# A recommender tower on one core: table transfers over all partitions, ids by a product, rounding ahead of copies, groups between pair products, two batches of 256

## The chip, the cores and the metric

The kernel runs on one of the eight cores of a Trainium2 chip. The metric is the device time of one execution in microseconds (us), the median of several. TensorE (PE) multiplies, VectorE (DVE) and ScalarE (ACT) do elementwise work, GpSimd (POOL) issues the gathers, SyncE (SP) issues nearly all other transfers; 16 DMA engines carry them.

## The reference

For each of 512 samples, 26 embedding rows of 128 numbers are looked up and joined with the dense features to 27 vectors. All 351 pairwise dot products, the dense features twice, and three layers follow.

```python
e = jnp.stack([tbl_0[ids[:, 0]], ..., tbl_25[ids[:, 25]]], axis=1)         # (512, 26, 128)
combined = jnp.concatenate([dense[:, None, :], e], axis=1)                  # (512, 27, 128)
interactions = jnp.einsum('bfd,bgd->bfg', combined, combined)
z = jnp.concatenate([dense, interactions[:, iu, ju]], axis=1)               # iu, ju: a < b
h = jnp.concatenate([z, dense], axis=1)                                     # (512, 607)
h = jnp.maximum(h @ W_top1 + b_top1, 0.0)                                   # 607 x 512
h = jnp.maximum(h @ W_top2 + b_top2, 0.0)                                   # 512 x 256
y = h @ W_top3                                                              # 256 x 1
```

One table has 125,000 rows, the others 12,500, 1,250 or 1,000. All is float32.

## The kernel before

The batch is cut into four quarters of 128 samples (t = 0 to 3). The embeddings end up transposed in `e_t` (128 numbers on the partitions; sample, vector), by two ways.

**Units (one-hot).** Twelve small tables are read whole, in seven units of one or two tables (UNITS): unit 0 has one table of 1,000 rows, units 1 to 4 two of 1,000, unit 5 two of 1,250, unit 6 one of 1,250. A table of 1,000 (1,250) rows lies on 125 partitions (KR) in 8 (10) steps of 128 columns. For each step VectorE compares the ids, which a broadcast transfer has put on all partitions, with the row number of each partition (L278), which gives a one-hot matrix; TensorE multiplies the table's step with it and adds up over the steps in a PSUM bank (L494, L498). Exactness comes from splitting each table: ScalarE casts it to the reduced float32r (`table_hi`, L334), VectorE subtracts that from the table (`table_lo`, L260), and both parts are multiplied. `table`, `table_hi` and `table_lo` have two places, one for even and one for odd units; one-hot matrices are a ring of four, ids a ring of three, PSUM sums two pairs of banks. When a unit's sums are complete ScalarE copies them to `e_t` (keep_unit, L340).

**Gathers.** The other 14 tables are gathered row by row by GpSimd, 56 indirect DMAs (L243), a quarter after the other, in groups of 4, 4, 4 and 2. TensorE transposes a group into a PSUM bank (transpose_group, L409), and a copy puts it into `e_t` (keep_group; ScalarE's L346 for quarters 0 and 1, VectorE's L284 for 2 and 3). The list BEFORE_UNIT says which groups TensorE takes ahead of each unit.

**Pair products.** For each quarter 32 samples x 4 go through TensorE as 64 products of 108 columns in 8 PSUM banks, three banks turning round (L431); ScalarE and VectorE copy every other bank into `gs` (keep_products, L355, L293), which shares its space with the tables. SP writes a quarter to DRAM (L219) and reads it back with the pairs on the partitions (`z`, L223, L227).

**Top layers** (L454 to L478) run over two batches, quarters 0 to 2 (384 samples) and quarter 3 (128).

Each engine runs its own list in order, and semaphores join them. SP's list (L184 to L229), per unit: wait for a place for the ids, ids transfer, wait until the tables of the unit two before are cast and subtracted, two transfers per table (112 partitions and 13). Behind unit 6 come the weights, then the folding. ScalarE's list per unit k: copies of the groups before unit k, keep_unit(k-1), cast of unit k+1. VectorE's list: the one-hot steps of unit k, with the subtraction of the first table of unit k+1 ahead of the third step from the end and that of the second ahead of the last.

## Time and profile before

| | us |
|---|---|
| median of 3 runs (129.69 to 131.78) | 130.4 |
| the profiled execution | 131.14 |
| its span in the profile | 129.3 |

| engine | busy us | share of the span |
|---|---|---|
| TensorE products | 109.7 | 85% |
| VectorE | 70.4 | 54% |
| GpSimd | 61.0 | 47% |
| ScalarE | 37.3 | 29% |

The profiled execution took 1.84 us more than its span, which lies around the first and last instruction. The traffic is 17.77 MB. In rows below, "L494" is line 494 of the kernel before; "125x512" is partitions x elements; PEclk is TensorE's granted clock as a share of 2.4 GHz; "[1.84 <-DMA ...]" is the engine's idle time ahead of the instruction and what ended it.

### The profile page before, as it was taken

What the parts mean: (1) busy time and instruction counts of PE and PEld (TensorE: products, weight loads), DVE (VectorE), ACT (ScalarE), POOL (GpSimd) and SP (SyncE); (2) the same over time, 40 slices, a digit from 0 to 9 for tenths busy, and PEclk for the clock granted to TensorE, in tenths of its full rate; (3) what the DMA queues carried; (4) which work ended last, traced back from release to release, by engine and by line L of the source; (5) the groups of instructions that cost most, each with busy time, mean ns of one, the idle gap of its engine ahead of it and who ended that gap; (6) DMA issues with size and microseconds to landing.
All of it is one profiled execution on the core that took longest, in us unless ns stands there. A gap on an engine that the chain in (4) does not pass through costs nothing.

```text
span 129.3 us, 1642 instructions
## 1 busy us (share of the span) xinstructions
PE 109.7 (85%) x620; PEld 86.4 (67%) x620; DVE 70.4 (54%) x106; ACT 37.3 (29%) x59; POOL 61.0 (47%) x64
## 2 busy tenths in 40 slices
PE   0095069999989989889999799997988999999993
PEld 0062037778758768658888699987968965554691
DVE  0360378698798796997979264444363311010121
ACT  3120331364706508309004133331311311101211
POOL 3877788787878887977877875000000000000000
PEclk9999855599999999999999999999999999999999
DMA  2999999999999999999521112213333202200000
GB/s 61 242 269 233 283 243 241 255 236 211 251 224 253 230 204 218 252 255 221 140 61 47 53 48 61 78 43 75 96 77 101 56 29 89 56 0 0 0 5 0
DMA packets 9025, 17.77 MB, mean 137 GB/s; under 512 B 4664, under 2 KB 4666, under 8 KB 9016
## 3 DMA queue, kind: packets, MB, share of 16 engines
q1 hardware_dynamic: 7220, 13.98, 43.6%
q0 software_dynamic: 1792, 3.67, 12.6%
q8 instruction: 5, 0.08, 0.3%
q14 instruction: 4, 0.03, 0.1%
q10 hardware_dynamic: 4, 0.00, 0.0%
HBM read 16.15 MB, written 1.50 MB: 137 GB/s over the span
## 4 chain that ended last, share of the span: by engine, by line
PE 62%; DVE 10%; DMA 9%; issue 8%; ACT 7%; SPq 3%; ACTq 0%
PE ps L431 19%; PE ps L494 11%; PE ps L498 10%; DMA space<-in_tbl 9%; PE ps L456 8%; PE ps L469 5%; DVE one_hot L278 4%; DVE table_lo L260 3%; PE ps L409 3%; ACT table_hi L334 3%; PE ps L454 3%; ACT e_t L340 2%; DVE e_t L284 2%; SPq L201 1%; ACT e_t L346 1%
## 5 line engine op out<-in xcount | busy, mean ns | idle before, releaser
L243 POOL DMA_INDIRECT rows<-in_tbl,idx x56 | 60.2, 1075 | 17.9 <-issue 16.8
L494 PE MATMUL ps<-one_hot,table_hi 125*128 125x512 f32 x102 | 44.8, 439 | 14.4 <-DVE one_hot L278 7.7
L498 PE MATMUL ps<-one_hot,table_lo 125*128 125x512 f32 x102 | 43.2, 424 | 0.0
L278 DVE TENSOR_SCALAR one_hot<-space,row_no 125x1024 fp32r<-125x1024 int32 (+1 forms) x60 | 38.4, 685 | 6.3 <-DMA space<-in_oh_ids 3.8
L494 PEld LDWEIGHTS ps<-one_hot,table_hi 125*128 125x128 f32 x102 | 21.1, 207 | 22.8 <-DVE one_hot L278 12.1
L431 PE MATMUL ps<-e_t 128*108 128x108 f32 x256 | 25.1, 259 | 1.7 <-DVE e_t L284 1.7
L431 PEld LDWEIGHTS ps<-e_t 128*108 128x108 f32 x256 | 24.7, 175 | 2.2 <-DVE e_t L284 2.2
L498 PEld LDWEIGHTS ps<-one_hot,table_lo 125*128 125x128 f32 x102 | 21.1, 207 | 4.5 <-DVE table_lo L260 0.4
L260 DVE TENSOR_TENSOR table_lo<-space,table_hi 125x1024 fp32r<-125x1024 f32 (+2 forms) x13 | 15.6, 1198 | 11.4 <-ACT table_hi L334 11.4
L334 ACT CAST table_hi<-space 125x1024 fp32r<-125x1024 f32 (+2 forms) x13 | 13.6, 1043 | 17.7 <-DMA space<-in_tbl 17.7
L293 DVE COPY space<-ps 108x432 f32<-108x432 f32 x16 | 9.7, 608 | 15.6 <-PE ps L431 15.6
L355 ACT COPY space<-ps 108x432 f32<-108x432 f32 x16 | 8.3, 519 | 22.2 <-PE ps L431 22.2
L456 PE MATMUL ps<-z,w 117*128 117x384 f32 (+1 forms) x48 | 11.7, 380 | 0.0
L346 ACT COPY e_t<-ps 128x512 f32<-128x512 f32 (+1 forms) x8 | 4.0, 536 | 23.1 <-PE ps L409 23.1
L456 PEld LDWEIGHTS ps<-z,w 117*128 117x128 f32 x48 | 7.5, 190 | 3.2
L300 DVE TENSOR_SCALAR h<-ps,b 128x384 f32<-128x384 f32 (+1 forms) x4 | 1.9, 484 | 13.5 <-PE ps L456 13.5
L409 PE MATMUL ps<-ident,rows 128*128 128x128 f32 x56 | 8.0, 274 | 1.2 <-issue 0.7
L340 ACT COPY e_t<-ps 128x512 f32<-128x512 f32 x12 | 6.6, 603 | 6.2 <-PE ps L498 6.2
L409 PEld LDWEIGHTS ps<-ident,rows 128*128 128x128 f32 x56 | 6.4, 141 | 2.7 <-issue 2.0
L469 PE MATMUL ps<-h,w 128*128 128x384 f32 (+1 forms) x32 | 7.3, 380 | 0.0
L469 PEld LDWEIGHTS ps<-h,w 128*128 128x128 f32 x32 | 4.9, 191 | 2.1
L284 DVE COPY e_t<-ps 128x512 f32<-128x512 f32 (+1 forms) x8 | 4.7, 617 | 2.7 <-PE ps L409 2.7
(23 smaller groups left out, 19.7 us busy)
## 6 DMA issues: line engine op xcount, KB each, us to landing
space<-in_tbl SPq DMA_DIRECT2D x8, 448.0 KB
space<-in_oh_ids SPq DMA_DIRECT2D x5, 512.0 KB, 8.3
space<-in_tbl SPq DMA_DIRECT2D x3, 560.0 KB
fold<-space SPq DMA_DIRECT2D x16, 91.1 KB
rows<-in_tbl,idx POOLq DMA_INDIRECT x56, 7.0
w<-in_w SPq DMA_DIRECT2D x1, 702.0 KB
z<-fold SPq DMA_DIRECT2D x4, 156.0 KB
space<-in_oh_ids SPq DMA_DIRECT2D x2, 256.0 KB, 5.2
```

The costliest lines, as they stand in the source:

```text
L243: nc.gpsimd.indirect_dma_start(out=rows[:, t, n, :], out_offset=None, in_=tables[f], in_offset=bass.IndirectOffsetOnAxis(ap=idx[:, t, f:f ...
L260: nc.vector.tensor_tensor(table_lo[0:KR, k % 2, i, c0:c1], table[0:KR, k % 2, i, c0:c1], table_hi[0:KR, k % 2, i, c0:c1].bitcast(fp32), AL ...
L278: nc.vector.tensor_scalar(one_hot[0:KR, n % OH_RING, 0:n_ids], ids_all[0:KR, k % IDS_RING, 0:n_ids], row_no[0:KR, by, c:c + 1], None, ALU. ...
L293: nc.vector.tensor_copy(gs[0:S * F, t % 2, :, :, S * j:S * (j + 1)], gram_bank(i).rearrange("p (b g s) -> p s g b", s=S, g=F)).then_inc(gs ...
L334: nc.scalar.copy(table_hi[0:KR, k % 2, i, c0:c1], table[0:KR, k % 2, i, c0:c1]).then_inc(hi_ready, 1)
L340: nc.scalar.copy(e_t[:, :, 1 + TABLE0[k] + i, :], bank[:, 2 * (k % 2) + i, :].rearrange("p (g s) -> p g s", s=S)).then_inc(table_kept, 1)
L409: last = nc.tensor.transpose(group_bank(n)[:, i, :], rows[:, t, 4 * q + i, :], ident[:])
L431: last = nc.tensor.matmul(gram_bank(i)[:, g * S * F:(g + 1) * S * F], both, both, start=True, stop=True)
L456: last = nc.tensor.matmul(top_bank(b, n), w1[0:ZP, c, n_cols], z[0:ZP, t0:t1, :, c, :], start=False, stop=c == SLOTS - 1)
L469: last = nc.tensor.matmul(top_bank(b, 4 + m), w2[:, n, m * P:(m + 1) * P], h1[:, n, top_part(b)], start=n == 0, stop=n == N1 - 1)
L494: nc.tensor.matmul(bank[:, 2 * (k % 2) + i, :], table_hi[0:KR, k % 2, i, rows_c], picked, start=c == 0, stop=False)
L498: last = nc.tensor.matmul(bank[:, 2 * (k % 2) + i, :], table_lo[0:KR, k % 2, i, rows_c], picked, start=False, stop=c == CHUNKS[k] - 1)
```

## The change

- Tables of 1,000 rows now use all 128 partitions: the first 896 rows as 7 consecutive rows a partition, and the last 128 rows of the table, one a partition, as the eighth step (1,250 rows: 9 and one more). Rows that would be counted twice get the row number -1 in that last step. Each table thus comes by one large transfer and one of 128 rows of 512 bytes; unit 0's large one is cut in two.
- The ids of unit 0 come as one row of 2 KB. TensorE multiplies them with a row of ones into a PSUM bank, and ScalarE copies the bank to where the broadcast used to put them.
- SP asks for a unit's tables ahead of its ids. The transfer of idx is issued by ScalarE. The weights wait until the copies of unit 4 are done.
- Cast and subtraction go in halves, first halves of both tables and then second halves. ScalarE casts unit k+1 before it copies unit k-1 and the groups. Unit 1's subtractions stand among unit 1's own steps; for later units they stand one each ahead of the last three steps of the unit before, and the fourth behind them.
- ScalarE keeps all groups. Two groups stand ahead of each of units 2 to 6, one behind unit 6, and the other five between banks of the pair products (AFTER_BANK). Four banks turn round instead of three.
- The top layers run over two batches of 256.

```diff
-KR = 125
+CHUNKS = [-(-ROWS[unit[0]] // P) for unit in UNITS]
+SIZES = [(8, 1000), (10, 1250)]
-TOP = [(0, 3), (3, 4)]
-BEFORE_UNIT = [[], [], [(0, 0), (0, 1)], [(0, 2), (0, 3)], [(1, 0)], [(1, 1), (1, 2)], [(1, 3)]]
+TOP = [(0, 2), (2, 4)]
+BEFORE_UNIT = [[], [], [(0, 0), (0, 1)], [(0, 2), (0, 3)], [(1, 0), (1, 1)], [(1, 2), (1, 3)], [(2, 0), (2, 1)]]
+AFTER_UNITS = [(2, 2)]
+AFTER_BANK = {(0, 2): (2, 3), (1, 2): (3, 0), (1, 6): (3, 1), (2, 4): (3, 2), (2, 6): (3, 3)}
-        GRAM_BANKS = 3
+        GRAM_BANKS = 4
+        def half(k, h):
+            n = CHUNKS[k] // 2 * D
+            return slice(h * n, (h + 1) * n)
+        def rounded(k, i, h):
+            return 2 * TABLE0[k] + h * len(UNITS[k]) + i + 1
@@ block.sync
-            sp.dma_start(idx[:], idx_dram).then_inc(idx_in, 16)
+            sp.dma_start(ids0_i[:], oh_ids[:, 0:BATCH]).then_inc(ids0_in, 16)
             for k, unit in enumerate(UNITS):
+                if k >= 2:
+                    sp.wait_ge(hi_ready, 2 * TABLE0[k - 1])
+                    sp.wait_ge(lo_ready, 2 * TABLE0[k - 1])
+                for i, f in enumerate(unit):
+                    last = (CHUNKS[k] - 1) * D
+                    first = half(0, 0).stop if k == 0 else last
+                    src = tables[f][0:P * (CHUNKS[k] - 1), :].rearrange("(p c) d -> p (c d)", p=P)
+                    sp.dma_start(table[:, k % 2, i, 0:first], src[:, 0:first]).then_inc(table_in[k % 2][i][0], 16)
+                    if k == 0:
+                        sp.dma_start(table[:, 0, i, first:last], src[:, first:last]).then_inc(table_in[0][i][1], 16)
+                    sp.dma_start(table[:, k % 2, i, last:last + D], tables[f][ROWS[f] - P:ROWS[f], :]
+                                 ).then_inc(table_in[k % 2][i][1], 16)
                 if k >= IDS_RING:
                     sp.wait_ge(one_hot_ready, CHUNK0[k - IDS_RING + 1])
-                sp.dma_start(ids_all[:, k % IDS_RING, 0:n_ids], ...)
-                if k >= 2:
-                    last = len(UNITS[k - 2]) - 1
-                    sp.wait_ge(hi_ready, rounded(k - 2, last, CHUNKS[k - 2] - 1))
-                    sp.wait_ge(lo_ready, rounded(k - 2, last, CHUNKS[k - 2] - 1))
-                for i, f in enumerate(unit):
-                    ...
+                if k >= 1:
+                    to, from_ = ids_of(k)
+                    sp.dma_start(to, from_).then_inc(ids_in[k % IDS_RING], 16)
                 if k == 1:
                     sp.dma_start(dense[:], dense_t).then_inc(dense_in, 16)
+            sp.wait_ge(table_kept, TABLE0[5])
             sp.dma_start(wd[:], wd_dram).then_inc(wd_in, 16)
@@ block.gpsimd
+            pool.wait_ge(row_no_ready, 2)
+            for j, (c, n) in enumerate(SIZES):
+                nc.gpsimd.affine_select(out=row_no[:, j, c - 1:c], in_=row_no[:, j, c - 1:c], compare_op=ALU.is_ge,
+                                        fill=-1.0, base=n - P * c, pattern=[[0, 1]], channel_multiplier=1
+                                        ).then_inc(numbers_cut, 1)
             pool.wait_ge(idx_in, 16)
@@ block.vector
+            nc.vector.memset(ones[:].bitcast(fp32), 1.0).then_inc(ids0_ready, 1)
+            dve.wait_ge(ids0_in, 16)
+            nc.vector.tensor_copy(ids0[:], ids0_i[:]).then_inc(ids0_ready, 1)
+            dve.wait_ge(numbers_cut, 2)
             for k, unit in enumerate(UNITS):
+                next_halves = []
+                if 1 <= k < len(UNITS) - 1:
+                    next_halves = [(i, h) for h in range(2) for i in range(len(UNITS[k + 1]))]
                 for c in range(CHUNKS[k]):
+                    if k == 0 and c in (2, 4):
+                        table_rest(0, 0, c // 2 - 1)
+                    if k == 1 and c < 3:
+                        for i, h in [[(0, 0), (1, 0)], [(0, 1)], [(1, 1)]][c]:
+                            table_rest(1, i, h)
+                    if c >= CHUNKS[k] - 3:
+                        for i, h in next_halves[c - CHUNKS[k] + 3:][:1]:
+                            table_rest(k + 1, i, h)
                     ...
+                for i, h in next_halves[3:]:
+                    table_rest(k + 1, i, h)
-            keep_group(2, 0)
             dve.wait_ge(wd_in, 16)
             nc.vector.tensor_tensor(wd[:, 0, :], wd[:, 0, :], wd[:, 1, :], ALU.add).then_inc(wd_ready, 1)
-            keep_products(0)
-            ...
+            for t in range(NT):
+                keep_products(t)
@@ block.scalar
+                    if (t, j) in AFTER_BANK:
+                        keep_group(*AFTER_BANK[t, j])
+            act.dma_start(idx[:], idx_dram).then_inc(idx_in, 16)
+            act.wait_ge(ids0_spread, 1)
+            nc.scalar.copy(ids_all[:, 0, 0:BATCH], bank[:, 7, :]).then_inc(ids0_kept, 1)
             round_unit(0)
-            round_unit(1)
             for k in range(len(UNITS)):
+                if k + 1 < len(UNITS):
+                    round_unit(k + 1)
+                if k >= 1:
+                    keep_unit(k - 1)
                 for t, q in BEFORE_UNIT[k]:
                     keep_group(t, q)
-                if k >= 1:
-                    keep_unit(k - 1)
-                    if k + 1 < len(UNITS):
-                        round_unit(k + 1)
                 ...
@@ block.tensor
+                    if (t, j) in AFTER_BANK:
+                        transpose_group(*AFTER_BANK[t, j])
+            pe.wait_ge(ids0_ready, 2)
+            nc.tensor.matmul(bank[:, 7, :], ones[:], ids0[:], start=True, stop=True).then_inc(ids0_spread, 1)
             pe.wait_ge(ident_ready, 1)
             ...
-            transpose_group(2, 0)
-            products(0)
-            ...
+            for t, q in AFTER_UNITS:
+                transpose_group(t, q)
+            for t in range(NT):
+                products(t)
```

## Rows read from the trace of the kernel before

**Rows 1.** Chain of waits, in order of time: start us, us, what.
```profile
24.48 0.43 PE ps L498
...
57.72 0.88 PE ps L409 x8
...
72.32 0.23 PE ps L498
...
73.90 6.08 PE ps L431 x64
...
97.58 6.33 PE ps L431 x64
...
120.98 0.42 PE ps L454 x2
...
127.50 0.26 ACT y L368
```

**Rows 2.** Busy time by stage; at the end PEclk, DMA share, GB/s.
```profile
0.00:8.00 8.00, 1.33 (x3) 0.89 (x4) 2.97 (x8) 2.52 (x3) 5.11 (x12) 1.00 0.66 170
8.00:16.00 8.00, 3.51 (x9) 2.20 (x7) 1.78 (x3) 1.04 (x1) 5.88 (x7) 0.94 1.04 265
16.00:24.00 8.00, 6.65 (x15) 4.73 (x16) 6.13 (x10) 2.09 (x3) 6.46 (x6) 0.50 1.04 245
24.00:32.00 8.00, 8.00 (x38) 6.47 (x37) 7.12 (x9) 3.97 (x6) 6.06 (x7) 0.92 1.02 230
...
48.00:56.00 8.00, 7.47 (x34) 5.55 (x32) 6.92 (x9) 3.99 (x5) 6.47 (x6) 1.00 1.03 237
```

**Rows 3.** Timeline of ScalarE, casts: start us, us, instruction, wait before it.
```profile
16.67 1.04 ACT L334 CAST table_hi<-space 125x1024 fp32r<-125x1024 f32 x1 [1.84 <-DMA space<-in_tbl]
...
34.25 1.05 ACT L334 CAST table_hi<-space 125x1024 fp32r<-125x1024 f32 x1 [0.50 <-DMA space<-in_tbl]
...
42.94 1.05 ACT L334 CAST table_hi<-space 125x1024 fp32r<-125x1024 f32 x1 [0.25 <-DMA space<-in_tbl]
...
52.51 1.27 ACT L334 CAST table_hi<-space 125x1280 fp32r<-125x1280 f32 x1 [0.94 <-DMA space<-in_tbl]
```

**Rows 4.** DMA issues: what, count, KB each, median us to landing.
```profile
space<-in_tbl SPq DMA_DIRECT2D x8, 448.0 KB
space<-in_oh_ids SPq DMA_DIRECT2D x5, 512.0 KB, 8.3
...
space<-in_tbl SPq DMA_DIRECT2D x8, 52.0 KB
```

**Rows 5.** Timeline of SP's queue: the first table of unit 4.
```profile
29.49 0.38 SPq L201 DMA_DIRECT2D space<-in_tbl  x1
```

**Rows 6.** DMA queues: packets, MB, share of the 16 engines' span.
```profile
q0 software_dynamic: 1792, 3.67, 12.6%
```

**Rows 7.** Timeline of GpSimd: the first, the 36th and the last gather.
```profile
2.83 1.10 POOL L243 DMA_INDIRECT rows<-in_tbl,idx  x1 [1.18 <-DMA idx<-in_idx]
...
50.29 1.05 POOL L243 DMA_INDIRECT rows<-in_tbl,idx  x1 [0.30 <-issue]
...
78.84 0.94 POOL L243 DMA_INDIRECT rows<-in_tbl,idx  x1 [0.30 <-issue]
```

**Rows 8.** Groups by shape: count, busy us, mean ns, idle before.
```profile
L278 DVE TENSOR_SCALAR one_hot<-space,row_no 125x1024 fp32r<-125x1024 int32 x42 | 29.8, 760 | 1.7 <-PE ps L498 1.7
...
L260 DVE TENSOR_TENSOR table_lo<-space,table_hi 125x1024 fp32r<-125x1024 f32 x8 | 9.7, 1219 | 10.1 <-ACT table_hi L334 10.1
...
L340 ACT COPY e_t<-ps 128x512 f32<-128x512 f32 x12 | 6.6, 603 | 6.2 <-PE ps L498 6.2
...
L260 DVE TENSOR_TENSOR table_lo<-space,table_hi 125x512 fp32r<-125x512 f32 x2 | 1.4, 690 | 0.2 <-ACT table_hi L334 0.2
```

**Rows 9.** Timeline of SP's queue: folding of the last quarter.
```profile
104.64 3.27 SPq L219 DMA_DIRECT2D fold<-space  x4
...
110.04 1.26 SPq L227 DMA_DIRECT2D z<-fold  x3
```

More of the change, by code:

```diff
@@ L25 @@
 NQ = len(GROUPS)
-KR = 125
 CMAX = 10
-CHUNKS = [ROWS[unit[0]] // KR for unit in UNITS]
+CHUNKS = [-(-ROWS[unit[0]] // P) for unit in UNITS]
+SIZES = [(8, 1000), (10, 1250)]
 CHUNK0 = [sum(CHUNKS[:k]) for k in range(len(UNITS) + 1)]
@@ L130, in dlrm_tower @@
         transposed = sem("transposed")
-        kept_act = sem("kept_act")
-        kept_dve = sem("kept_dve")
+        kept = sem("kept")
         gram_done = sem("gram_done")
@@ L198, in _ @@
-                for i, f in enumerate(unit):
-                    src = tables[f].rearrange("(p c) d -> p (c d)", p=KR)
-                    for h, (c0, c1) in enumerate(parts(k)):
-                        sp.dma_start(table[0:112, k % 2, i, c0:c1], src[0:112, c0:c1]
-                                     ).then_inc(table_in[k % 2][i][h], 16)
-                        sp.dma_start(table[112:KR, k % 2, i, c0:c1], src[112:KR, c0:c1]
-                                     ).then_inc(table_in[k % 2][i][h], 16)
+                if k >= 1:
+                    to, from_ = ids_of(k)
+                    sp.dma_start(to, from_).then_inc(ids_in[k % IDS_RING], 16)
@@ L255, in table_rest @@
+            dve.wait_ge(numbers_cut, 2)
             def table_rest(k, i, h):
[L256 to L257 removed]
+                cols = half(k, h)
+                dve.wait_ge(hi_ready, rounded(k, i, h))
                 if k >= 2:
                     dve.wait_ge(one_hot_used, CHUNK0[k - 1])
[L260 to L262 removed]
+                nc.vector.tensor_tensor(table_lo[:, k % 2, i, cols], table[:, k % 2, i, cols],
+                                        table_hi[:, k % 2, i, cols].bitcast(fp32), ALU.subtract).then_inc(lo_ready, 1)
@@ L326, in round_unit @@
             def round_unit(k):
-                for i in range(len(UNITS[k])):
-                    for h, (c0, c1) in enumerate(parts(k)):
-                        before = len([j for j in range(k) if j % 2 == k % 2 and i < len(UNITS[j]) and h < len(parts(j))])
-                        act.wait_ge(table_in[k % 2][i][h], 32 * (before + 1))
+                for h in range(2):
+                    for i in range(len(UNITS[k])):
+                        uses = 1 + len([j for j in range(k) if j % 2 == k % 2 and i < len(UNITS[j])])
+                        act.wait_ge(table_in[k % 2][i][h], 16 * (uses + int((k % 2, i, h) == (0, 0, 1))))
                         if k >= 2:
                             act.wait_ge(one_hot_used, CHUNK0[k - 1])
-                        nc.scalar.copy(table_hi[0:KR, k % 2, i, c0:c1], table[0:KR, k % 2, i, c0:c1]
+                        nc.scalar.copy(table_hi[:, k % 2, i, half(k, h)], table[:, k % 2, i, half(k, h)]
                                        ).then_inc(hi_ready, 1)
```

120 lines of the change are left out of this document (41 added, 79 removed).

## The prediction

> **What bounds the kernel now.** I read the chain of waits first. It has four stretches: the first table transfers; products with one-hot matrices, up to 72.55 us; pair products, 73.90 to 103.9 us; the top layers, up to the last copy at 127.50 us [rows 1]. TensorE works nearly without a break from 20 us on, so the busy shares alone would call it the bound. The table by stage says otherwise: from 16 to 56 us the DMA engines are occupied without a break at 230 to 245 GB/s [rows 2], and ScalarE's first steps on the tables of a unit still wait for them at 34.25, 42.94 and 52.51 us [rows 3], as they do for the second table of unit 1 at 16.67. With the sizes of [rows 4] I add up what SP has queued up to the second table of a unit: 2,320 KB for unit 1 (idx 52, ids 256 and 512, tables 500 and 1,000), 5,600 for unit 3, 7,112 for unit 4, 8,874 for unit 5. Against 16.67, 34.25, 42.94 and 52.51 us this is a straight line: landing = 3.9 us + KB / 183. A line through four units is a queue that never runs dry: unit 4 was asked for at 29.49 us [rows 5] and landed 13 us later. The remainder is the gathers: 3.67 MB in the 76 us that GpSimd issues them is 48 GB/s [rows 6, 7]. So **up to 52 us the order and volume of SP's queue set the pace**. VectorE is close behind: a unit of 8 steps costs it 8 x 0.70 (42 steps of 0.76 overlap a little) + 2 x 1.15 = 7.9 us [rows 8]. So is TensorE: 32 products at 0.23 plus 8 transposes 0.88 make 8.2 us [rows 1]. The line's period is (1,000 + 512) / 183 = 8.3 us.
>
> **Front.** The ids of unit 0 shrink from 256 KB to 2 KB, and unit 0's cover is a chain of a cast, one product and a copy. None of these stands in the trace; the nearest are 0.43 us for a half-rate product [rows 1] and 0.60 for ScalarE's PSUM copy of 512 [rows 8]. I take 0.2 + 0.4 + 0.6 us, and together with about 2 us landing they end near 4.7 us, beside the table's own landing; bounds 4 to 6. Two affine selects and the move of idx to ScalarE's queue put GpSimd back by 0.5 to 1.5 us, hidden while gathers are not late (see below). The low part of unit 1 no longer stands inside unit 0 on VectorE, so unit 0 doesn't stop in its middle.
>
> Tables now stand ahead of the ids of their own unit. Up to the second table of unit 1 the queue holds 52 + 512 + 1,024 = 1,588 KB: 12.6 us instead of 16.67. The ids come at 2,100 KB: 15.4 us. VectorE then does two half low parts and one one-hot (0.6 + 0.6 + 0.7), so TensorE starts unit 1 near 17.3 us instead of 20. It has been idle for some 5 us by then; before, such an idle stretch was followed by 0.43 us per product, a granted clock of 0.50 or 1.2 GHz, until 25 us [rows 1, 2]. I assume the same: 14 products at 0.43 and 18 at 0.23, 10.2 us, unit 1 ends at 27.5 (30.1 before). With the clock kept up it would gain 2.8 us that the queue takes back at unit 5.
>
> **Units 2 to 6.** The 13-row transfers go; each table becomes 448 KB (576 for ten steps) plus a 64 KB piece of 512-byte rows, +2.4% of bytes. Gone ahead of unit 5's second table: 254 KB of ids 0, 512 KB of its own ids; added: 138 KB. The sum is 8,246 KB: **49.0 us instead of 52.5**. SP's waits are no brake: the last low half of unit 3, which lets unit 5 be asked for, is due near 35 us, when the queue holds work to 42 us. What follows the landing: one cast 0.7, a low half 0.75, a one-hot 0.7, a low half 0.75, a one-hot 0.7, the last four products 0.92 and two groups of transposes 0.65: unit 5 starts at 54.2 instead of 58.6. TensorE's own chain (27.5 + 0.9 + 7.4 + 0.65 + 7.4 + 0.9 + 7.4 + 0.65) allows 52.9, so the queue is the later by a little. The halves cost VectorE 4 x 0.60 against 2 x 1.15, 0.1 us a unit. Rounding ahead of the copies takes 1.1 us of copy and up to 1.1 of groups from in front of the cast [rows 3]; it pays only where the tables have landed, so I count nothing beyond the line. Unit 5: 9.2; two groups 0.9 (moved here from later); unit 6: 4.6. **The units end at 68.9, 3.65 us earlier.**
>
> **Pair products.** ScalarE copies unit 6 out (0.60 plus 0.3 of signalling), then they start: 69.9. Before, 73.90 to 103.9 is 30.0 us, of which 24.9 are products (four stretches of 6.1 to 6.3); the rest is groups that wait for VectorE's copies. Now four banks turn round and the groups stand between banks: 24.9 + 16 x 0.11 + 0.4 for the last group, which products 3 wait for = 27.1 us, end at 97.0. ScalarE takes six more copies, 0.6 each, with 1 us idle per bank pair, so they are covered. If the cover fails, it costs at most 3 us. The gathers for these groups: the 36th ends at 51.3, the last at 79.8 us [rows 7]; the last is wanted near 89. Covered.
>
> **Late weights.** They are issued when unit 4's copies are done, behind unit 6's cast (its table lands at 9,396 KB, 55.2 us): about 57 us. 1,726 KB at 183 KB/us is 9.4, so 66 to 67. ScalarE and VectorE wait for them before the first product's copy, near 70.3. Cost nothing, 3.5 us of slack; each us beyond is a us lost.
>
> **Two batches of 256.** The first stretch of 384 and the second of 128 take 17.1 and 6.5 us (103.9 to 120.98 to 127.5) [rows 1]; columns are the same, so two of about 11.3 and 12.0: the last step's ScalarE and copies are wider by 0.1 each. What the small last batch covered: SP's folding of the last quarter ran from 104.64 to 111.3 plus about 2 us of landing [rows 9], 9.4 us behind the products' end. The first batch is now 11.3 instead of 17.1: slack 1.9 us. 25.4 becomes 25.3.
>
> **Sum.** -3.65 (units), -3.25 (products), -0.1: 129.3 becomes 122.3 of span, 124.1 against the profiled 131.14. The runs' median stands 0.74 below that execution: **123.4 us**.
>
> **A rule against it.** The small pieces have packets of 512 bytes; the gathers' packets took 12.6% of 16 x 129.3 us over 1,792, 0.145 us each [rows 6]. As a bound, 8 packets an engine at 0.145 are 1.16 us a table; the bound below is no cost beyond bytes. I take none, because the 52 KB transfer of 13 rows that disappears [rows 4] is as small as the one that comes. The Trainium skill ("DMA: Bandwidth & Descriptors", Bandwidth) warns that transfers of 64 KB are dominated by their descriptors, 0.95 us for one; as an estimate from that page the eleven pieces would add some 6.6 us over their bytes, and the forecast would stand at 130.0. The trace neither shows nor excludes it: its line has such small transfers in it all along.
>
> **Rivals.** (1) **Forecast, 0.58**: queue near its old line; with 175 KB/us unit 5's second table lands at 51.0 and all ends 2.0 later; with 200 the ids of unit 1 come 1.0 earlier and TensorE's own chain is the floor, 2.3 earlier: 121.1 to 125.4 us. (2) **The queue gets faster, 0.22.** For: by 16 us 3.48 MB had moved [rows 2]; less 0.62 of gathers that is 0.48 MB more than the 2.38 (2,320 KB) queued up to the table that still had not landed, so some of the 16 engines lag, and equal shares might end that. Against: at 230 to 245 GB/s they are all shown occupied. It needs 250 KB/us and TensorE's clock back before unit 2: ids of unit 1 at 12.3, units' end near 62. Then the gathers bound it: last one at 79.8 + 1 of delay, 2.4 to land, transpose, copy and signalling 0.7, products 6.3: 90.2, plus 25.3: 115.5 of span, 116.6 us. The Trainium skill (same page, "Why a DMA increments its semaphore by 16 and not by 1") says that a transfer is split over the largest number of engines up to 16 that divides its rows: 16 for the 112 rows, 13 for the 13, so the fullest engine carries 8 rows before and after, which speaks against this rival. No row of this profile shows single engines. (3) **The queue gets slower, 0.12**: 165 KB/us puts that table at 53.9 and the units' end at 73.8; -2.1 in all, 128.3. (4) **Slower, 0.05**: each small piece costs its 1.16 us on top, 12.8 by unit 5; the units end at 81.7, +5.8 in all, 136.2 us. It decides from 0.63 us a table, and by 2% from 0.87. (5) **The line was not a bound, 0.03**, and the queue only followed the requests: then VectorE's order decides and the gain is the products' 3.3 us: 127.
>
> Range 116 to 128: rival 2 and most of 3 are in. About 2% is what a measurement tells from no change: faster 0.84, within 0.11, slower 0.05.
>
> **What would show it.** In the changed profile: unit 1's casts near 9 and 13 us; unit 5's last cast near 49; last one-hot product near 69; groups in the products without idle before L431's matmuls; first copy of products not waiting for weights; no wait for z ahead of the second batch. Casts of unit 5 before 45 us speak for rival 2, past 54 for 3 or 4. Wrong altogether: weights after 70 us, or TensorE at 0.43 us a product past unit 1.

## The result, and the profile after

Median 116.52 us (115.75 to 116.77, 4 runs) against 130.08 (129.69 to 131.78) before: ratio 0.896, 95% interval 0.891 to 0.901. The forecast was 123.4. The profiled execution took 116.77 us with a span of 115.0, so 14.3 us went out of the span of 129.3 where the working had 7.0. Some executions of a kernel are some per cent longer than the rest; the ratios leave them out and the medians don't, so the two need not match to the last digit.

| place | before | forecast | after |
|---|---|---|---|
| ids of unit 1 have landed | | 15.4 | 11.45 |
| unit 1 starts on TensorE | 16.54 | 17.3 | 13.46 |
| unit 1 ends | 30.28 | 27.5 | 23.00 |
| unit 5 starts | 58.60 | 54.2 | 47.91 |
| last one-hot product ends | 72.55 | 68.9 | 62.42 |
| pair products start | 73.90 | 69.9 | 63.15 |
| pair products end | 103.9 | 97.0 | 89.6 |
| from there to the end | 25.4 | 25.3 | 25.4 |

The starts of unit 1 are those of its first product in TensorE's timeline, the other places from unit 1's end on those of the chains of waits. The prediction had 20 for unit 1's start before. Its first four products ran there from 16.54, and at 19.42 it went on:

```profile
16.54 0.80 PE L494 MATMUL ps<-one_hot,table_hi 125*128 125x512 f32 x1 [5.03 <-DVE one_hot L278]
```

The chain of waits of the changed kernel (start us, us, what), beside [rows 1], holds one transfer, behind it 3.2 us of VectorE's work, and from there to the top layers nothing but TensorE, save a wait of 0.28 us ahead of the pair products:

```profile
4.38 7.05 DMA space<-in_oh_ids
11.45 1.29 DVE table_lo L286 x2
12.74 0.67 DVE one_hot L313
13.41 0.60 DVE table_lo L286
14.01 0.68 DVE one_hot L313
...
23.00 0.87 PE ps L430 x8
...
57.00 0.87 PE ps L430 x8
62.42 0.44 PE ps L430 x4
62.86 0.28 issue
63.15 2.50 PE ps L449 x24
...
82.58 6.99 PE ps L449 x72
89.57 0.45 PE ps L474 x2
```

From 23.00 to 62.42 every stretch on it is TensorE's. What the casts of ScalarE wait for says the same; the timeline (start us, us, instruction, wait before it), beside [rows 3]:

```profile
13.96 0.62 ACT L355 CAST table_hi<-space 128x512 fp32r<-128x512 f32 x1 [3.31 <-DMA space<-in_tbl]
15.51 1.66 ACT L355 CAST table_hi<-space 128x512 fp32r<-128x512 f32 x3 [0.92 <-DMA space<-in_tbl]
23.09 2.19 ACT L355 CAST table_hi<-space 128x512 fp32r<-128x512 f32 x4 [4.37 <-PE ps L520]
31.26 1.14 ACT L355 CAST table_hi<-space 128x512 fp32r<-128x512 f32 x2 [4.05 <-PE ps L520]
...
39.20 2.61 ACT L355 CAST table_hi<-space 128x640 fp32r<-128x640 f32 x4 [4.02 <-PE ps L520]
```

Unit 2's tables (13.96, 15.51) are the last that a cast waits for. From unit 3 on it waits until TensorE gives its buffer back, all halves of a unit then run in one piece (the row at 31.26 is cut by the edge of its view), and unit 5's begin at 39.20: casts of unit 5 before 45 us were my sign for rival 2. The table by stage (stretch, its length, then PE, PEld, DVE, ACT, POOL; PEclk, DMA share, GB/s), beside [rows 2]:

```profile
8.00:16.00 8.00, 4.92 (x18) 3.38 (x17) 5.52 (x10) 3.06 (x6) 6.17 (x7) 0.93 0.93 341
16.00:24.00 8.00, 8.00 (x36) 6.54 (x35) 8.00 (x13) 3.63 (x7) 5.98 (x7) 0.86 0.89 285
24.00:32.00 8.00, 8.00 (x40) 6.66 (x39) 7.49 (x12) 3.95 (x9) 6.11 (x6) 1.00 0.75 229
...
40.00:48.00 8.00, 8.00 (x40) 6.64 (x40) 7.94 (x13) 4.41 (x9) 6.47 (x6) 1.00 0.44 154
```

From 8 to 16 us 341 GB/s moved where 265 did before, at a share of 0.93 instead of 1.04. Later the share falls to 0.75 and 0.44: the queue waits for its buffers. TensorE has 8.00 us of work in every 8, and so nearly has VectorE.

TensorE's timeline at the start of unit 1 shows the idle time and what the clock did:

```profile
13.46 0.50 PE L516 MATMUL ps<-one_hot,table_hi 128*128 128x512 f32 x1 [3.00 <-DVE one_hot L313]
...
17.75 0.63 PE L520 MATMUL ps<-one_hot,table_lo 128*128 128x512 f32 x1
...
18.71 0.40 PE L516 MATMUL ps<-one_hot,table_hi 128*128 128x512 f32 x1
```

After 3.00 us of idleness the first four products still start 0.23 to 0.34 us apart. From 14.73 to 18.18 starts lie 0.43 apart, eight products, and from 18.48 on 0.23 again (the length in a row overlaps the next product). The granted clock of 0.93 and 0.86 in the two stages agrees: as an estimate, 7% and 14% of 8 us short at half the clock are 3.4 us. I had 5 us of idleness and 14 products.

### The profile page after: what moved, and what is told of

It is laid out like the page before. It is cut to its first block, busy times and chain, and to the rows that moved or that the text cites. A ratio compares the mean times of both kernels' runs of the same rounds, so it can differ in the third digit from the quotient of the medians.

```text
span 115.0 us, 1698 instructions
## 1 busy us (share of the span) xinstructions
PE 105.2 (92%) x621; PEld 89.4 (78%) x621; DVE 66.2 (58%) x111; ACT 41.8 (36%) x79; POOL 58.3 (51%) x68
## 4 chain that ended last, share of the span: by engine, by line
PE 84%; DMA 6%; SPq 3%; DVE 3%; ACT 1%; issue 1%
PE ps L449 21%; PE ps L516 19%; PE ps L520 19%; PE ps L476 9%; DMA space<-in_oh_ids 6%; PE ps L430 5%; PE ps L489 5%; PE ps L474 3%; DVE table_lo L286 2%; DVE one_hot L313 1%; SPq L211 1%; SPq L208 1%; PE ps L496 1%; ACT h L388 1%; PE ps L498 1%
## 5 line engine op out<-in xcount | busy, mean ns | idle before, releaser
L516 PE MATMUL ps<-one_hot,table_hi 128*128 128x512 f32 x102 | 42.4, 415 | 4.4 <-DVE one_hot L313 4.3
L520 PE MATMUL ps<-one_hot,table_lo 128*128 128x512 f32 x102 | 41.7, 409 | 0.2 <-DVE table_lo L286 0.2
L313 DVE TENSOR_SCALAR one_hot<-space,row_no 128x1024 fp32r<-128x1024 int32 (+1 forms) x60 | 38.8, 679 | 4.2 <-PE ps L520 2.4
L516 PEld LDWEIGHTS ps<-one_hot,table_hi 128*128 128x128 f32 x102 | 20.2, 198 | 9.8 <-DVE one_hot L313 3.9
L449 PEld LDWEIGHTS ps<-e_t 128*108 128x108 f32 x256 | 24.9, 175 | 0.6 <-issue 0.5
L520 PEld LDWEIGHTS ps<-one_hot,table_lo 128*128 128x128 f32 x102 | 20.2, 198 | 4.9 <-DVE table_lo L286 0.7
L355 ACT CAST table_hi<-space 128x512 fp32r<-128x512 f32 (+1 forms) x24 | 14.2, 645 | 23.6 <-PE ps L520 16.0
L286 DVE TENSOR_TENSOR table_lo<-space,table_hi 128x512 fp32r<-128x512 f32 (+1 forms) x24 | 17.0, 713 | 2.3 <-DMA space<-in_oh_ids 2.3
L476 PE MATMUL ps<-z,w 117*128 117x256 f32 x48 | 11.7, 379 | 0.0
L367 ACT COPY e_t<-ps 128x512 f32<-128x512 f32 (+1 forms) x16 | 8.1, 544 | 0.0
L489 PE MATMUL ps<-h,w 128*128 128x256 f32 x32 | 7.2, 379 | 0.0
```

The source lines that it names most:

```text
L286: nc.vector.tensor_tensor(table_lo[:, k % 2, i, cols], table[:, k % 2, i, cols], table_hi[:, k % 2, i, cols].bitcast(fp32), ALU.subtract). ...
L313: nc.vector.tensor_scalar(one_hot[:, n % OH_RING, 0:n_ids], ids_all[:, k % IDS_RING, 0:n_ids], row_no[:, by, c:c + 1], None, ALU.is_equal) ...
L355: nc.scalar.copy(table_hi[:, k % 2, i, half(k, h)], table[:, k % 2, i, half(k, h)]).then_inc(hi_ready, 1)
L449: last = nc.tensor.matmul(gram_bank(i)[:, g * S * F:(g + 1) * S * F], both, both, start=True, stop=True)
L476: last = nc.tensor.matmul(top_bank(b, n), w1[0:ZP, c, n_cols], z[0:ZP, t0:t1, :, c, :], start=False, stop=c == SLOTS - 1)
L489: last = nc.tensor.matmul(top_bank(b, 4 + m), w2[:, n, m * P:(m + 1) * P], h1[:, n, top_part(b)], start=n == 0, stop=n == N1 - 1)
```

## The experiments

The kernel before was timed again beside each of four groups of experiments: 130.14 us beside the first four below (old tables, new tables in the kernel before, 112 + 16, transfers alone), 131.15 beside ids ahead, unit 0's ids by broadcast, the whole old queue and copies first, 132.01 beside the two pairs, the cycles and unit 1's ids by products, 130.57 beside the rest. So ratios compare across groups, microseconds only within one.

### Shape of the transfers

**Old tables in the changed kernel.** All else stays, 112 + 13 rows come back:

```diff
-                    sp.dma_start(table[:, k % 2, i, 0:first], src[:, 0:first])...
-                    sp.dma_start(table[:, k % 2, i, last:last + D], tables[f][ROWS[f] - P:ROWS[f], :])...
+                    for c0, c1, h in cuts:
+                        for p0, p1 in ((0, 112), (112, KR)):
+                            sp.dma_start(table[p0:p1, k % 2, i, c0:c1], src[p0:p1, c0:c1])...
```

> The changed kernel with the old table transfers: 125 partitions, 112 and 13 rows of 4 KB, and no step with rows marked -1; order, ids, halves, groups, weights and batches stay changed. Theory S (the shape of the table transfers held the queue at 183 KB/us): the queue falls back to about 185 KB/us, unit 5's last cast is ready near 49 us, and the time is the 123 to 124 us of the prediction. Theory O (order and volume did it: less ids traffic ahead, weights late): within 1.5 us of the changed kernel, 115 to 118 us, with 300 GB/s and gaps in the DMA rows.

117.78 us (117.50 to 117.93, and one run of 123.47), ratio 0.909 (0.899 to 0.919). Its table by stage and ScalarE's cast of unit 5's second table:

```profile
24.00:32.00 8.00, 8.00 (x40) 6.63 (x39) 8.00 (x13) 4.33 (x9) 6.13 (x6) 1.00 1.04 250
32.00:40.00 8.00, 8.00 (x41) 6.74 (x40) 8.00 (x13) 4.12 (x8) 6.12 (x6) 1.00 1.05 259
```

```profile
43.17 1.98 ACT L347 CAST table_hi<-space 125x640 fp32r<-125x640 f32 x3 [3.17 <-DMA space<-in_tbl]
```

Here the queue does not run dry before unit 5's tables have landed, and each unit's second table is cast only as it lands, at 10.30, 18.48, 25.88, 33.53 and 43.17. Yet TensorE hardly notices: its one wait behind unit 1's start is 0.21 us, and the units end at 63.3, 0.9 later. Unit 1's second table is cast at 10.30, where my line has 12.6. Unit 5's lands 5.8 us ahead of my 49.0, and from unit 1's to unit 5's the queue takes 32.9 us for 6,554 KB, about 200 KB/us and not 183. So the shape by itself costs the changed kernel 0.013 of the time before, hardly more than the two intervals leave open. The time is that of theory O, the queue's rate and full share are not, and my line fails in this order of the queue even for the old shape.

**New tables in the kernel before.** The converse: its queue, in its order, with tables as 128 partitions and a 64 KB piece:

```diff
-                        sp.dma_start(table[0:112, k % 2, i, c0:c1], src[0:112, c0:c1])...
-                        sp.dma_start(table[112:KR, k % 2, i, c0:c1], src[112:KR, c0:c1])...
+                        sp.dma_start(table[:, k % 2, i, c0:min(c1, end)], src[:, c0:min(c1, end)])...
+                        if c1 > end:
+                            sp.dma_start(table[:, k % 2, i, end:c1], tables[f][ROWS[f] - P:ROWS[f], :])...
```

> The kernel before with only the table transfers changed: 128 partitions, one large transfer and one of 128 rows of 512 bytes per table, the last step's doubled rows marked -1. Theory S: the DMA rows show idle time between units, unit 1's second cast comes near 12.5 us instead of 16.7, the pace becomes the 8.9 us of VectorE waiting for ScalarE, and the time falls by 3 to 5 us to 125 to 127. Theory O: the queue stays at 183 KB/us and the time at 130 +- 1, or 1 us more for 2.4% more bytes and the small pieces.

125.08 us, ratio 0.967 (0.959 to 0.976). Table by stage:

```profile
8.00:16.00 8.00, 6.93 (x17) 4.54 (x16) 5.74 (x10) 2.30 (x3) 6.48 (x6) 1.00 1.04 378
24.00:32.00 8.00, 7.61 (x34) 5.66 (x33) 6.73 (x10) 3.83 (x6) 6.17 (x7) 1.00 0.70 236
```

378 GB/s where the same queue in the same order gave 265, at the same share of 1.04, and a share of 0.70 by 24 us. The shape alone takes the queue off the bound, and its units end at 65.6, as theory S had it. I had counted it as +2.4% of bytes.

**Equal shares without 128 partitions.** This splits the reason that I gave rival 2 (uneven 112 + 13) from another, where the rows land: the changed kernel, its large transfers cut at 112, and the rest 16 rows.

```diff
-                    sp.dma_start(table[:, k % 2, i, 0:first], src[:, 0:first])...
+                    for p0, p1 in ((0, 112), (112, 128)):
+                        sp.dma_start(table[p0:p1, k % 2, i, 0:first], src[p0:p1, 0:first])...
+                        ...
```

> The changed kernel with each large table transfer cut into 112 and 16 partitions, both multiples of 16, so no engine gets more rows than another; bytes and order unchanged. Theory S in the form 'uneven shares' (13 rows on 13 engines): fast as the changed kernel, 116 to 117.5 us. Theory S in the form 'where a row lands' (112 rows dealt out in sevens cross the lines on which 128 rows in eights fall): slow, 121 to 124 us, DMA share near 1 at about 240 GB/s. Theory O: 116 to 117.5 us.

119.33 us (117.05 to 123.43), ratio 0.909 (0.897 to 0.922). One row of its table by stage (of an execution of 120.13 us):

```profile
24.00:32.00 8.00, 8.00 (x41) 6.68 (x40) 8.00 (x13) 4.23 (x8) 6.13 (x6) 1.00 1.06 256
```

The rate and the full share of the old shape. The time is below the 121 to 124 that I expected of this outcome and can't decide, since the old shape itself costs so little here; the queue can, and so does the next experiment: equal shares are not the cause.

**Transfers alone.** SP issues table transfers and nothing else runs; no result is computed. Phases in order: 112 rows; 112 + 13; 112 + 16; 128 rows of 4 KB; 128 of 3.5 KB; the changed kernel's pair (3.5 KB rows and a 512-byte piece); 128 rows of 512 bytes; ids by broadcast.

> No tower at all: only SP's transfers, four tables at a time, each phase waited for: (1) 112 rows of 4 KB; (2) 112 and 13; (3) 112 and 16; (4) 128 rows of 4 KB; (5) 128 of 3.5 KB; (6) the same with 128 rows of 512 bytes; (7) sixteen of 128 rows of 512 bytes; (8) four broadcasts of 4 KB of ids to 128 partitions. The output is zeros. Theory S 'uneven shares': 1, 3, 4, 5 alike near 350 GB/s or more, 2 slower by 8 to 7. 'Where a row lands': 1, 2, 3 near 240 GB/s, 4 and 5 350 or more. Theory O: 1 to 6 alike; then 8 is the slow one (under 200 GB/s). If small pieces are dear, 7 stays under 150 GB/s.

A stretch inside each phase (no work on the engines; PEclk, DMA share, GB/s):

```profile
4.00:8.00 4.00, 0.00 (x0) 0.00 (x0) 1.00 0.99 272
13.00:17.50 4.50, 0.00 (x0) 0.00 (x0) 1.00 0.99 259
23.50:28.00 4.50, 0.00 (x0) 0.00 (x0) 1.00 1.01 285
32.00:36.00 4.00, 0.00 (x0) 0.00 (x0) 1.00 1.02 412
39.00:43.00 4.00, 0.00 (x0) 0.00 (x0) 1.00 0.97 351
47.00:53.00 6.00, 0.00 (x0) 0.00 (x0) 1.00 0.94 316
56.00:62.00 6.00, 0.00 (x0) 0.00 (x0) 1.00 0.49 137
66.00:70.00 4.00, 0.00 (x0) 0.00 (x0) 1.00 0.99 397
```

One transfer over all partitions gets 412 GB/s, the same bytes as 112 + 16 rows 285, and 112 rows by themselves 272: the limit comes with the 112 rows, not with the small remainder. The length of the rows counts too, 351 with 3.5 KB and 316 in the changed kernel's own mix. The share is 0.94 to 1.02 in all of these. These stretches leave out the start and the landing of a phase; with both, four tables as 112 + 16 rows take 9.55 us and as 128 rows of 4 KB 7.54. Where the 512-byte pieces stand alone, SP's issue is the limit, one per 0.47 us at a share of 0.49. In the mix the phase of four tables takes 8.9 us, against 7.5 for the same bytes in rows of 4 KB: 0.33 us a table. Against the 8.2 of the 3.5 KB rows alone a piece adds 0.17 us, its bytes included, not the 1.16 on top of them of my upper bound.

Two rules of the Trainium skill bear on these rows. The one that I weighed ("DMA: Bandwidth & Descriptors", "Why a DMA increments its semaphore by 16 and not by 1") gives 112 rows and 128 the same sixteen engines. From that I took the same rate, and 272 and 412 disagree. The one that I missed ("SBUF — State Buffer", "Can I just issue two DMAs to hit both halves?") says that two transfers are not fused and that only one spanning all 128 partitions reaches all 16 ports. 285 against 412 agrees. The same page's table of ports ("Door 1: The DMA port swizzle") does not explain the size: by it partitions 0 to 111 touch all 16 ports, four of them with half of their partitions, and a count of ports would give 112 rows the full rate. Why they are so slow stays open. That it matters where a row lands, my other form of theory S, is what is left, and no run shows it by itself.

### Order and front of the queue

**Ids ahead of the tables**, as before:

```diff
             for k, unit in enumerate(UNITS):
+                (wait and transfer of the ids of unit k)
                 ... (tables of unit k)
-                (wait and transfer of the ids of unit k)
```

> The changed kernel with each unit's ids asked for ahead of its tables again. Theory C (TensorE's unbroken chain from unit 1's start sets the units' end, and the queue only decides when unit 1 starts): unit 1 needs its ids and both tables, and the sum of the two is the same, so it starts within 0.7 us of 13.5 us; time 116 to 117.5 us. Theory Q (the queue's order sets the pace of all units, as predicted): unit 5's tables come 512 KB later, 2 to 2.8 us, time 118.5 to 119.5 us.

118.08 us, ratio 0.911 (0.896 to 0.925). Unit 1 starts at 15.18, 1.7 later; the expectation of a start within 0.7 us of 13.5 missed, for the tables now arrive late: unit 1's second is cast at 13.12. Afterwards TensorE runs unbroken to the end of the units, as theory C has it; the time falls between the ranges of the two theories.

**Unit 0's ids by broadcast**, 256 KB at the head instead of 2 KB and a product:

```diff
-            sp.dma_start(ids0_i[:], oh_ids[:, 0:BATCH]).then_inc(ids0_in, 16)
+            sp.dma_start(ids_all[:, 0, 0:BATCH], oh_ids[:, 0:BATCH].partition_broadcast(P)).then_inc(ids_in[0], 16)
```

> The changed kernel with unit 0's ids as the 256 KB broadcast at the head of SP's queue, without the one-row product. Theory C: all of unit 1's inputs come later by what the broadcast takes there, and the whole span with them: by the old line's 183 KB/us 1.4 us, by the changed kernel's 350 GB/s 0.8 us, by the 140 GB/s of the first microseconds before 1.8 us; time 117.3 to 118.3 us. Theory Q: 1.4 us in the front that the queue's later slack takes back, 116.5 to 117.2 us.

118.63 us, ratio 0.914 (0.899 to 0.929). Unit 0 starts late, at 7.15, and unit 1 at 13.58, behind it with 0.23 us of idleness. So the clock stays up and unit 1 ends at 22.27, earlier than in the changed kernel. The front costs nothing by then; the loss comes with a gather, for which TensorE waits 1.71 us, while the first gather had started at 6.14 and not at 2.85, as its indices landed late beside the broadcast:

```profile
6.14 1.12 POOL L266 DMA_INDIRECT rows<-in_tbl,idx  x1 [4.04 <-DMA idx<-in_idx]
58.89 0.66 PE L422 MATMUL ps<-ident,rows 128*128 128x128 f32 x4 [1.71 <-DMA rows<-in_tbl,idx]
```

So the time lies near theory C's range by another mechanism.

**The whole old queue**: old shape, ids first, broadcast, and idx at SP's head, all else as changed.

> The changed kernel with SP's whole old front: idx and the ids broadcast from SP, ids ahead of tables, 125 partitions in 112 and 13; halves, rounding first, groups, late weights and batches stay changed. Theory Q with the old line: unit 5's last cast is ready at 52.5 us as before, units end near 72, time 126 to 127 us. Theory C: the queue's pace has slack once casts go first and VectorE doesn't wait inside unit 0; unit 1 starts 3 to 4 us later than 13.5, the rest follows without a break, time 120 to 122 us.

126.05 us, ratio 0.969 (0.948 to 0.990). Its casts of second tables:

```profile
15.93 1.66 ACT L342 CAST table_hi<-space 125x512 fp32r<-125x512 f32 x3 [2.30 <-DMA space<-in_tbl]
...
34.44 1.67 ACT L342 CAST table_hi<-space 125x512 fp32r<-125x512 f32 x3 [1.85 <-DMA space<-in_tbl]
...
42.94 1.67 ACT L342 CAST table_hi<-space 125x512 fp32r<-125x512 f32 x3 [2.12 <-DMA space<-in_tbl]
...
52.88 1.98 ACT L342 CAST table_hi<-space 125x640 fp32r<-125x640 f32 x3 [2.73 <-DMA space<-in_tbl]
```

These are the times of [rows 3] within 0.8 us, and the units end at 72.83 (72.55 before). This kernel has the halves, rounding first, four banks, late weights and both batches: **none of it moves the end of the units while the queue is old.** The span of the profiled execution, of 127.3 us, is 125.5 against 129.3, and 3.6 of the 3.8 us lie in the products, 26.4 long instead of 30.0.

**Two of the three undone.** Old shape with ids first, and old shape with the broadcast:

```diff
+KR = 125                                   # both: tables as 112 + 13 rows
+                (ids of unit k ahead of its tables)             # the first
+            sp.dma_start(ids_all[:, 0, 0:BATCH], ...partition_broadcast(P))   # the second
```

> The changed kernel with two old parts together: tables over 125 partitions in 112 and 13, and ids ahead of tables; unit 0's ids still by the product. Each part alone was 117.8 and 118.1 us, the whole old front 126.05. Theory A (either part alone leaves the queue ahead of TensorE, and only together do they make it the bound): unit 5's tables later than in the first experiment by about 512 KB / 204 = 2.5 us, past TensorE's 48.4, time 120.5 to 123 us. Theory B (the losses add): 117.8 + 118.1 - 116.5 = 119.4 us.

> The changed kernel with the old table transfers (112 and 13) and unit 0's ids as a broadcast ahead of everything; tables ahead of ids. Theory A: the 254 KB cost about 1.3 us more in the queue and 2 us in the front, unit 1 starts near 15.5 us, time 119 to 121 us. If the broadcast does more than its bytes (rings that it leaves uneven), unit 5's last cast comes past 47 us and the time is 122 or more.

124.77 us, ratio 0.951 (0.942 to 0.959), and 121.48 us (120.12 to 123.04; before 132.01). In the first, unit 1 starts at 16.32 after 4.49 us of idleness, with further waits of 1.14 and 1.13, and the second tables are cast at 14.26, 23.3, 31.89, 39.61 and 49.62: 185 KB/us. In the second at 11.38, 19.39, 26.76, 34.49 and 44.41. Undone singly, shape and order cost 0.013 and 0.015 of the time before, little beside intervals of 0.01 and 0.015; undone together 0.055. Either of the two is nearly enough to put TensorE's chain ahead of the queue; they are substitutes. The broadcast is no third one. Its pair has no ratio of its own, but its two fastest executions, 120.12 and 120.58, lie 3.6 and 4.1 us above the changed kernel, where the single losses add up to 3.4 (across groups, so only roughly), and what TensorE waits for in it is again a gather, 2.14 us at 42.63, the first having started at 5.61.

**Order alone, without the kernel.** Table and ids transfers of four units in cycles, without buffer waits; nothing is computed. Six phases: 112 + 13 with ids first, with ids last; 128 partitions with ids first, last; tables alone, 112 + 13, then 128.

> No tower: SP alone queues the front's transfers for four units back to back, each phase waited for: (1) ids, then two tables in 112 and 13 rows; (2) the same, ids last; (3) ids first, tables over 128 partitions with small pieces; (4) ids last, the same; (5) tables alone 112 and 13; (6) tables alone, 128. The output is zeros. The shape alone decides: 1 and 2 equal, near 280 GB/s (22 us for 6.1 MB), 3 and 4 equal, near 350 (18 us). If order matters by itself for 112 rows, 1 is slower than 2 by 5% or more.

```profile
0.70:25.70 25.00, 0.48 (x1) 0.00 (x0) 1.00 0.91 248
25.70:52.50 26.80, 0.00 (x0) 0.00 (x0) 1.00 0.89 231
52.50:71.80 19.30, 0.00 (x0) 0.00 (x0) 1.00 0.87 326
71.80:92.90 21.10, 0.00 (x0) 0.00 (x0) 1.00 0.85 299
```

128 partitions take 21 to 23% off a cycle in either order; tables alone take 18.9 us in the old shape and 14.2 in the new. Ids last is 7 to 9% slower, the opposite of the kernel, where 112 + 13 ran at about 200 KB/us with ids last and at 185 with ids first. Why the order changes the old shape's rate inside the kernel stays open.

### The other parts

**Copies first** on ScalarE, as before:

```diff
-                if k + 1 < len(UNITS):
-                    round_unit(k + 1)
-                if k >= 1:
-                    keep_unit(k - 1)
                 for t, q in BEFORE_UNIT[k]:
                     keep_group(t, q)
+                if k >= 1:
+                    keep_unit(k - 1)
+                if k + 1 < len(UNITS):
+                    round_unit(k + 1)
```

> The changed kernel with ScalarE's old order: copies of the groups, copies of the unit, then the cast of the next unit. Theory C: casts come 1.6 to 2.2 us later after the end of a unit, and VectorE, which has about 1 us of slack a unit against TensorE's 8.2, falls behind: each of units 2 to 5 grows by 0.3 to 1 us, time 118 to 120 us. Rival (the casts have slack since halves are wanted only from the third step from the end): 116.3 to 117 us.

117.10 us, ratio 0.904 (0.889 to 0.918), which holds the changed kernel's 0.896; the medians are 0.6 us apart. Theory C's 118 to 120 missed: TensorE's longest wait between unit 1's start and the pair products is 0.28 us, as in the changed kernel.

**Batches of 384 and 128**, `TOP = [(0, 3), (3, 4)]` for `[(0, 2), (2, 4)]`:

> The changed kernel with the old batches of 384 and 128. The forecast's cost: 0.1 us either way, 116.3 to 116.9 us. Rival (the wide first batch waits for the third quarter's z, which SP finishes about 2 us behind the end of the products now that products run without gaps): the first batch starts 1 to 2 us late, 117.5 to 118.5 us.

121.22 us (119.18 in the fastest execution, 121.18 to 122.46 in the other three), against 116.66 for the next kernel, timed beside it, which times as the changed one. Its chain of waits, and its table by stage (of the execution of 121.18 us):

```profile
85.92 3.04 PE ps L449 x32
88.96 3.12 issue
92.08 0.88 PE ps L474 x2
```

```profile
92.00:96.00 4.00, 3.92 (x9) 2.21 (x10) 0.00 (x0) 0.00 (x0) 0.00 (x0) 0.69 0.29 87
96.00:100.00 4.00, 4.00 (x13) 2.36 (x12) 0.62 (x1) 0.58 (x1) 0.00 (x0) 0.89 0.22 47
```

The first batch needs the third quarter's z, whose transfers SP issues from 88.81 to 90.44; TensorE stands still for 3.12 us, 1.6 of them behind the last of these issues, and comes back at a granted clock of 0.69. The profile names no releaser ("issue"), so that it waits for z is inferred from the order of its list. The old batches were good only while the products were slow enough to cover that folding. By the fastest execution two of 256 are worth 2.5 us here, by the median 4.6; I had 0.1, as I compared the new batches with the old ones behind the old products.

**Weights early**, without SP's wait:

```diff
-            sp.wait_ge(table_kept, TABLE0[5])
             sp.dma_start(wd[:], wd_dram).then_inc(wd_in, 16)
```

> The changed kernel without SP's wait ahead of the weights, so they are asked for right behind unit 6 at about 39.5 us. The forecast: weights are hidden either way, 116.3 to 116.8 us. Rival (they press on the gathers of quarter 2, which land later): up to 1 us more, as a wait for a gather ahead of unit 6.

116.66 us, ratio 0.899 (0.893 to 0.906): nothing either way.

**Groups between the products' stretches** rather than amid their banks:

```diff
-AFTER_BANK = {(0, 2): (2, 3), (1, 2): (3, 0), (1, 6): (3, 1), (2, 4): (3, 2), (2, 6): (3, 3)}
+AFTER_BANK = {(0, 7): (2, 3), (1, 6): (3, 0), (1, 7): (3, 1), (2, 6): (3, 2), (2, 7): (3, 3)}
```

> The changed kernel with the five late groups at the last banks of quarters 0 to 2 instead of amid them, so that TensorE waits for ScalarE's copy ahead of each quarter's first product. By the forecast's rows a wait is 0.6 (copy) + 0.3 for quarters 1 and 3 and one and a half copies for quarter 2: 2 to 3 us more, 118.5 to 119.5 us. Rival (banks already filled hide it): under 0.7 us.

117.11 us, ratio 0.903 (0.896 to 0.910): 0.5 us beside the kernel with early weights, not the 2 to 3 that I expected. Of the products' 3.6 us 0.9 is no gain at all: 24 transposes stood between the pair products before and 16 do now, at 0.11 us each, and the other 8 moved ahead of them. The rest should come from what else changed there (banks that turn round, ScalarE's share of the copies); this is argued, and the two were not taken apart.

### A version past both

What was left is the idle time ahead of unit 1. **Unit 1's ids, too, by one-row products**:

```diff
+            sp.dma_start(ids_all[0:1, 2, :], oh_ids[:, BATCH:3 * BATCH]).then_inc(ids1_in, 16)
...
+            for i in range(2):
+                nc.tensor.matmul(bank[:, 5 + i, :], ones[:], one_hot[0:1, 3, i * BATCH:(i + 1) * BATCH],
+                                 start=True, stop=True).then_inc(ids1_spread, 1)
```

> A step beyond the changed kernel: unit 1's ids too come as one row (4 KB), are spread by two products and copied by ScalarE, so no 512 KB of ids stands between unit 1's tables and unit 1. Theory C (TensorE's chain from unit 1's start sets the time): unit 1 starts when its tables are cast, near 10.7 us instead of 13.5, without the idle stretch that brings the half clock back (8 products at 0.43 instead of 0.23); 3 to 4 us less for the units, of which the gathers' end (last issued at 76.6 us) may take 0.5 to 1.5 back: 112.5 to 114.5 us. Theory Q: 1.5 us less, 115 us.

116.08 us (114.75 to 117.16), where the kernel before took 132.01; I had expected 112.5 to 114.5 or 115. Unit 1 starts at 11.62 after 0.36 us of idleness, at full clock, and ends at 20.3. At 55.97 TensorE waits 0.90 us for a gather, so a group was moved behind unit 6:

```diff
-BEFORE_UNIT = [..., [(1, 2), (1, 3)], [(2, 0), (2, 1)]]
-AFTER_UNITS = [(2, 2)]
+BEFORE_UNIT = [..., [(1, 2), (1, 3)], [(2, 0)]]
+AFTER_UNITS = [(2, 1), (2, 2)]
```

> Unit 1's ids by product as before (116.1 us beside 132.0 for the kernel before, ratio 0.87 to 0.88), and group 1 of quarter 2 transposed behind unit 6 instead of ahead of it. If its gather was what TensorE waited for, the wait of 1.1 us ahead of unit 6 goes and nothing comes in its place before the products, ratio 0.865 to 0.875, about 1 us faster. If the gathers bound everything behind, the same wait appears ahead of group 2 or at quarter 3: no gain.

**114.56 us** (113.83 to 114.99, 6 runs), ratio 0.882 (0.876 to 0.888), short of the 0.865 to 0.875 expected, and 2.1 us below the 116.66 of the kernel with early weights, timed beside it. The changed kernel's interval ends at 0.891, so unit 1's ids by products gain; that the moved group adds to it is not shown, for the first of the two kernels has no ratio and its fastest executions took 114.75 and 115.52. TensorE's timeline at unit 1, and the table by stage:

```profile
12.19 0.50 PE L534 MATMUL ps<-one_hot,table_hi 128*128 128x512 f32 x1 [0.55 <-DVE one_hot L324]
```

```profile
24.00:32.00 8.00, 8.00 (x40) 6.67 (x39) 8.00 (x14) 3.96 (x9) 6.17 (x7) 1.00 0.78 252
```

TensorE and VectorE both have 8.00 us of work in 8; the trace shows no wait of TensorE's between unit 1's start and the end of the units.

## Why the prediction was right in sign and wrong in size

- **What bounded the kernel: right.** With the old queue and all else changed, the units end where they did (126.05 us kernel). Rival 5, that the line was no bound, falls.
- **The step that failed is "units 2 to 6", with the front it starts from:** the line 3.9 us + KB / 183 was carried to a queue of another make-up. The line fitted four units because all four had the same transfers of 112 rows in the same order, ids first. The new shape in the old order moved 378 GB/s where the old had 265; the old shape ran at 200 KB/us with ids last, where it ran at 185 with ids first. The term was -3.65 us and measured -10.1. Put one of the two back, shape or order, and nearly all of the gain stays, so neither alone is the cause: with the old shape the time is 117.78, not the forecast's 123.4.
- **How the missing 6.5 us divide.** Unit 1 ends 4.5 us earlier than forecast: it starts 3.8 earlier, as its ids landed at 11.45 and not 15.4, and it had 8 half-clock products instead of 14. Unit 5 does not wait for its table, which I had 1.3 us behind TensorE's chain. The remaining 0.7 is in the units themselves. My own terms for TensorE's chain from unit 1's end to unit 5's start add up to 25.3 us (52.8, not 52.9), and it measured 24.9: the chain was right, its start was not. The 20 that I gave for unit 1's start before was a misreading, 16.54 by its first product; no term used it.
- **Why the range's inner case was too narrow:** it took 200 KB/us for the fastest queue and so had the ids of unit 1 at 14.4. They came at 11.45. TensorE's chain was the floor, as it says; what the floor stood on, the queue's front, was 3 us earlier.
- **Rival 2 gave the time, 116.6 against 116.52, for partly wrong reasons; that it is so near is luck.** Its queue, its ids (12.3 against 11.45) and the units' end (62 against 62.4) came about. The reason, equal shares, fell (112 + 16 rows). Its end did not come about either: the gathers were to hold the products until 90.2, but they end at 89.6 without any wait for a gather, the last one's instruction ending at 76.57 instead of 79.8 + 1. Its clock, which it wanted back before unit 2, was back at 18.2.
- **The argument against rival 2 was a misreading:** "at 230 to 245 GB/s they are all shown occupied" [rows 2]. The share was 0.99 at 272 GB/s and 1.02 at 412.
- **Products: 27.1 forecast, 26.4 measured.** 24.7 of products and 1.8 for the 16 transposes of five groups; the 0.4 for the last group was not waited for. The mechanism (no more waits for copies) holds; where the groups stand matters little.
- **Small pieces: right to count them low**, 0.17 us each by themselves, hidden here; the 130.0 worked out from 0.95 us a piece did not come about. Rivals 3 and 4 fall. **Weights: right**, they are issued at 49.69, not 57, and cost nothing. **Rounding first: right**, nothing beyond the line. **Top batches: right in the difference to before (25.4 both; the two stretches that I gave add up to 0.3 less, not 0.1), wrong in what they are worth**, since undoing them costs 2.5 us or more.

## What to carry to other kernels

A DMA share near 1 says that the engines are occupied, not that they are at their rate: compare GB/s with the same bytes in one transfer over 128 partitions before calling volume the bound. A line fitted to a queue may be moved to other volumes, not to another shape of transfer, and a "floor" on another engine has to be checked for what its own first event stands on. Changes that all relieve one bound are substitutes: undo shape or order and each looks small (0.013 and 0.015 of the time before), undo both and 0.055 comes back, undo the whole queue and 0.073.

## What the runs showed of the hardware that I had not expected

- By themselves, transfers of 112 partitions moved 272 GB/s, 112 + 13 259, 112 + 16 285, 128 of 4 KB rows 412, 128 of 3.5 KB rows 351.
- TensorE's granted clock fell with 3.00 us of idleness ahead of unit 1 (8 products at 0.43 us) and with 3.12 ahead of the batch of 384 (0.69 in the next 4 us), and stayed at 1.00 where unit 1 followed after 0.55. The length of the gap alone does not tell: it fell with 1.97 us (weights early), 2.20 (old tables) and 3.04 (ids first), and stayed with 1.25 (batches of 384, ahead of unit 1), 1.65 (groups at the ends) and 2.05 (copies first).
- What the fall cost was small. A later start with no gap (13.58, unit 0's ids by broadcast) finished unit 1 at 22.27, an earlier one (13.46) after the gap at 22.84 by TensorE's timeline; unit 1 took 8.7 us with unit 0's ids by broadcast, with copies first, with batches of 384 and with groups at the ends, where the clock stayed up, and 9.4 in the changed kernel's profile.
